# Loop products of a three-block decoder split into 64-partition pairs that alternate between the two halves of TensorE's rows

## The chip, the core and the metric

One core of one Trainium2 chip. The metric is the device time of one launch in microseconds, the median of the runs. Engines are named as in the profile: PE is TensorE (PEld its weight loads), DVE is VectorE, ACT is ScalarE, POOL is GpSimd, SP is SyncE, which here only issues DMAs.

## What is computed

A decoder layer over B = 8 sequences of S = 56 rows of D = 128, each with its own context of 1500 rows of 96. Three blocks, each followed by a residual sum and a layer norm: kernelised self attention, cross attention with 16 heads over the context, and a gated feed-forward of 384. Cut to the middle block, which takes nearly all the time:

```python
q = x @ Wq                     # (8, 56, 16 x 64)
k = context @ Wk               # (8, 1500, 16 x 64)
v = context @ Wv
sim = einsum('bhid,bhjd->bhij', q, k) * 64 ** -0.5
attn = softmax(sim, axis=-1)
out = einsum('bhij,bhjd->bhid', attn, v)
x = layernorm(x + out @ Wo + bo)
```

## The kernel before

The weights of the keys are folded into the queries and those of the values into the output projection, so that a sequence's cross attention works on the raw context: 896 queries (16 heads x 56 rows) of 96 numbers against 1500 context rows of 96. float32 values are split into a high and a low part of the type float32r, and each product is the sum of three: high x high, low x high, high x low.

After a setup of about 57 us (self attention, folded weights, queries of all sequences) a loop runs over the 8 sequences `b`. Buffers alternate by `par` = b modulo 2. A sequence has KT = 12 tiles `t` of KP = 125 context rows. In a tile:

- **Scores.** `scores(g, t, par, half)` runs for each half of the queries (448 columns) three products into a bank of `sc[t % 2]`: `ct_hi` x `q_hi`, `ct_lo` x `q_hi`, `ct_hi` x `q_lo` over 97, 96 and 96 partitions. `ct_*` is the transposed context; row 96 of `ct_hi` holds ones and row 96 of `q_hi` the negative row maxima, so that the first product subtracts the maximum.
- **Exponents.** ACT computes exp twice, into `p_full` and `p_hi`; DVE computes `p_lo` = `p_full` - `p_hi`.
- **Sums.** `sum_step` runs, two tiles later, three products per half of 125 partitions into `acc` (`cn_*` is the context as it lies, with a column of ones). After tile 11 `acc` is copied to `u`, in tile 1 of the next sequence, by ACT, one half after the other.

Between these, PE prepares the next sequence and finishes earlier ones at places that `ring_plan` fixes; all go through two banks `mx`, a ring (`ring(slot)` waits until the bank is free again). The preparation: transposes of the context in tiles 0 and 1 (4 units of 3 tiles); 21 products of 500 columns (`max_scores`) in tiles 2 to 9, whose maxima DVE reduces (`chunk_max`, L1039); in tile 10 `maxrow`, a transpose of the 7 columns of negative maxima, which DVE copies (L1048) and SP sends by a DMA into row 96 of `q_hi` (`place_maxima`, L464). The finish, once for two sequences, in every second sequence (a pair): the output projection `out` (24 PE instructions, tile 7), layer norm, `x2T`, `gate` and `up` (tiles 9 and 10), `down` (tile 11).

The normaliser of a sequence travels behind `collect`: row 96 of `u` by DMA to `sums`, a reciprocal on DVE, two DMAs through memory to `rsum_all`, products on POOL, and DMAs into `u_norm`, on which `out` waits.

Each engine runs its instructions in the order written; between engines there are semaphores. PE waits on no semaphore of its own in this loop.

## Time and profile before

| | |
|---|---|
| median of 3 runs | 371.32 us (371.21 to 372.09) |
| the profiled execution, its own time | 371.55 us |
| its span | 369.7 us |
| PE busy | 358.6 us, 97% |
| DVE busy | 273.2 us, 74% |
| ACT busy | 226.5 us, 61% |
| chain that ended last | PE 81%, DMA 5%, issue 5%, POOL 4% |

The span runs from the first to the last instruction; 1.85 us of the profiled execution's time lie around it. Busy time is the union of an engine's instructions. A matmul's start is recorded, its end is modelled and holds the pipeline's latency, so consecutive matmuls overlap in the rows: what one costs is the distance between starts. A released wait shows as idle time in front of an instruction, with what ended it.

### The profile page before, as it was taken

What the parts mean: (1) busy time and instruction counts of PE and PEld (TensorE: products, weight loads), DVE (VectorE), ACT (ScalarE), POOL (GpSimd) and SP (SyncE); (2) the same over time, 40 slices, a digit from 0 to 9 for tenths busy, and PEclk for the clock granted to TensorE, in tenths of its full rate; (3) what the DMA queues carried; (4) which work ended last, traced back from release to release, by engine and by line L of the source; (5) the groups of instructions that cost most, each with busy time, mean ns of one, the idle gap of its engine ahead of it and who ended that gap; (6) DMA issues with size and microseconds to landing.
All of it is one profiled execution on the core that took longest, in us unless ns stands there. A gap on an engine that the chain in (4) does not pass through costs nothing.

```text
span 369.7 us, 6659 instructions
## 1 busy us (share of the span) xinstructions
PE 358.6 (97%) x2029; PEld 300.3 (81%) x2029; DVE 273.2 (74%) x451; ACT 226.5 (61%) x326; POOL 118.7 (32%) x211
## 2 busy tenths in 40 slices
PE   8979997999999999999999999999999999999995
PEld 6859656888888888888888888888888888888884
DVE  3696886986798779776987697778986886654543
ACT  2785658656765676357656864466667664577710
POOL 6196402141217213605080408022634072003001
PEclk9999999999999999999999999999999999999999
DMA  7723001000012001200110012000210010002000
GB/s 206 205 74 85 4 0 64 0 0 2 1 39 82 2 0 43 78 0 0 36 45 38 0 38 60 21 2 1 57 62 0 2 55 0 0 3 72 2 1 9
DMA packets 16451, 12.86 MB, mean 35 GB/s; under 512 B 8816, under 2 KB 14440, under 8 KB 16432
## 3 DMA queue, kind: packets, MB, share of 16 engines
q1 hardware_dynamic: 15436, 11.48, 10.9%
q10 hardware_dynamic: 996, 1.14, 1.0%
q8 instruction: 11, 0.18, 0.2%
q14 instruction: 8, 0.07, 0.1%
HBM read 10.31 MB, written 0.25 MB: 29 GB/s over the span
## 4 chain that ended last, share of the span: by engine, by line
PE 81%; DMA 5%; issue 5%; POOL 4%; ACT 2%; SPq 2%; DVE 1%; POOLq 0%; DVEq 0%; ACTq 0%
PE acc L1284 31%; PE sc L1284 31%; PE mx L1284 14%; DMA rsum_all<-rsum_dram 2%; PE mx L1370 2%; DMA u_norm<-u 2%; SPq L483 2%; POOL phi L548 1%; DMA rsum_dram<-rsums 1%; POOL cn_lo L583 1%; DVE max_part L1039 1%; POOL u L593 1%; ACT p_full L796 0%; POOL x_sb L553 0%; ACT q_all L670 0%
## 5 line engine op out<-in xcount | busy, mean ns | idle before, releaser
L796 ACT ACTIVATE p_full<-sc 125x896 f32<-125x896 f32 x95 | 87.4, 920 | 99.1 <-PE sc L1284 98.8
L1056 DVE TENSOR_TENSOR p_lo<-p_full,p_hi 125x896 fp32r<-125x896 f32 x95 | 105.0, 1106 | 18.8 <-ACT p_hi L801 17.6
L1039 DVE TENSOR_REDUCE max_part<-mx 128x1 f32<-128x500 f32 x147 | 96.0, 673 | 18.0 <-PE mx L1284 16.1
L801 ACT ACTIVATE p_hi<-sc 125x896 fp32r<-125x896 f32 x95 | 86.7, 913 | 0.0
L1284 PE MATMUL acc<-p_hi,cn_hi 125*97 125x448 f32 x192 | 72.7, 378 | 0.0
L1284 PE MATMUL sc<-q_hi,ct_hi 97*125 97x448 f32 x192 | 72.2, 376 | 0.0
L1284 PE MATMUL sc<-q_hi,ct_lo 96*125 96x448 f32 x192 | 70.5, 367 | 0.0
L1284 PE MATMUL acc<-p_lo,cn_hi 125*97 125x448 f32 x192 | 70.2, 366 | 0.0
L1284 PE MATMUL sc<-q_lo,ct_hi 96*125 96x448 f32 x192 | 70.1, 365 | 0.0
L1284 PE MATMUL acc<-p_hi,cn_lo 125*97 125x448 f32 x192 | 70.1, 365 | 0.0
L1284 PE MATMUL mx<-ct_hi,q_hi 96*128 96x500 f32 x153 | 59.5, 392 | 0.7 <-ACT ct_hi L746 0.7
L574 POOL TENSOR_TENSOR q_lo<-q_all,q_hi 96x224 fp32r<-96x224 f32 x32 | 29.7, 958 | 60.3 <-DVE q_hi L1114 55.9
L583 POOL TENSOR_TENSOR cn_lo<-ctx_nat,cn_hi 125x96 fp32r<-125x96 f32 x96 | 44.3, 496 | 12.6 <-issue 12.6
L1284 PEld LDWEIGHTS sc<-q_hi,ct_lo 96*125 96x125 f32 x192 | 36.1, 188 | 4.3
L593 POOL TENSOR_TENSOR u<-u,rsum_all 96x224 f32<-96x224 f32 x14 | 10.5, 770 | 90.1 <-DMA rsum_all<-rsum_dram 90.1
L1284 PEld LDWEIGHTS sc<-q_hi,ct_hi 97*125 97x125 f32 x192 | 35.6, 186 | 4.6
L1284 PEld LDWEIGHTS sc<-q_lo,ct_hi 96*125 96x125 f32 x192 | 36.0, 188 | 3.3
L1284 PEld LDWEIGHTS acc<-p_hi,cn_lo 125*97 125x97 f32 x192 | 31.5, 164 | 8.8
L1284 PEld LDWEIGHTS acc<-p_lo,cn_hi 125*97 125x97 f32 x192 | 31.1, 162 | 7.8
L1284 PEld LDWEIGHTS acc<-p_hi,cn_hi 125*97 125x97 f32 x192 | 31.3, 163 | 4.7 <-issue 0.2
L1284 PEld LDWEIGHTS mx<-ct_hi,q_hi 96*128 96x128 f32 x153 | 28.6, 188 | 6.3 <-DVE ct_lo L925 1.0
L601 POOL TENSOR_TENSOR rstd<-ve,minus_half 128x1 f32<-128x1 f32 x8 | 4.4, 548 | 70.4 <-DVE ve L1072 70.4
(246 smaller groups left out, 388.8 us busy)
## 6 DMA issues: line engine op xcount, KB each, us to landing
ctx_nat<-in_ctx_dram SPq DMA_DIRECT2D x8, 562.5 KB
rsum_all<-rsum_dram SPq DMA_DIRECT2D x7, 336.0 KB, 3.0
u_norm<-u SPq DMA_DIRECT2D x14, 56.0 KB, 2.1
wq_nat<-in_L_xattn_Wq_dram ACTq DMA_DIRECT2D x1, 512.0 KB, 5.2
wo_nat<-in_L_xattn_Wo_dram SPq DMA_DIRECT2D x1, 512.0 KB, 7.7
u_norm<-u SPq DMA_DIRECT2D x14, 28.0 KB, 2.0
wk_nat<-in_L_xattn_Wk_dram ACTq DMA_DIRECT2D x1, 384.0 KB, 4.0
wv_nat<-in_L_xattn_Wv_dram SPq DMA_DIRECT2D x1, 384.0 KB, 6.3
```

The source lines that it names most:

```text
L483: sp.dma_start(u_norm[at:at + rows, c::3, par, 0:S], u[row:row + rows, :].rearrange("c (k r i) -> c r k i", r=4, i=S)[:, r]).then_inc(move ...
L548: done("pool", pool.tensor_scalar(phi[:, 0, j], phi[:, 0, j], SELF_EPS, None, ALU.add), ("eps", j))
L574: last = pool.tensor_tensor(q_lo[par][:, cols], q_all[:, b, cols], q_hi[par][0:C, cols].bitcast(F32), ALU.subtract)
L583: last = pool.tensor_tensor(cn_lo[par][:, n, 0:C], ctx_nat[:, par, n], cn_hi[par][:, n, 0:C].bitcast(F32), ALU.subtract)
L593: last = pool.tensor_tensor(u_heads[:, r], u_heads[:, r], r_heads[:, r], ALU.mult)
L601: pool.tensor_tensor(rstd2[:], ve2[:], minus_half[:, 0:1], ALU.pow).then_inc(rstd_ready, 1)
L796: act.activation(p_full[t % 2][:].rearrange("k (s q) -> k s q", s=2), sc[t % 2][0:KP, :, 0:QH], ACT.Exp)
L801: act.activation(p_hi[t % 3][:].rearrange("k (s q) -> k s q", s=2), sc[t % 2][0:KP, :, 0:QH], ACT.Exp).then_inc(phi_ready, 1)
L1039: dve.tensor_reduce(max_part[:, j, c:c + 1], mx[at % 2][:, 0:KC], AX.X, ALU.max).then_inc(mx_freed, 1)
L1056: dve.tensor_tensor(p_lo[t % 3][:], p_full[t % 2][:], p_hi[t % 3][:].bitcast(F32), ALU.subtract).then_inc(plo_ready, 1)
L1284: return pe.matmul(dst, lhsT, rhs, start=start, stop=stop, skip_group_check=True)
L1370: last = pe.transpose(mx[unit % 2][0:C, KP * n:KP * n + KP], ctx_nat[:, par, 3 * unit + n], ident[0:KP, 0:KP])
```

## The change

Every product of the loop, except in the last tiles, is split by partitions: one part reads partitions 0 to 63 (`LOW`), one partitions 64 and up (`HIGH`), and the parts are written in an order in which LOW and HIGH alternate and two neighbours write different banks.

- **Scores.** The 289 partitions of a half's three products are packed into five parts instead of six: rows 64 to 95 of high x high and of high x low together fill one HIGH part (rows 96 to 127 of `ct_hi` and `q_lo` become copies), and for the second half of the queries the low part of high x high moves to HIGH (`k_low`, `q_low`, copies). Both halves take ten parts. The maximum now is row 96 of `q_hi` against ones in row 96 of `ct_lo`.
- **Order of a tile.** `first_scores` (6 parts), `second_sums` of tile t-3 (6), `second_scores` (4), `first_sums` of tile t-2 (6). Before a second group PE waits for a semaphore of its own, which the last part of the first group raises, since a bank changes from one half of the partitions to the other.
- **Maxima.** Each is a LOW part of 64 and a HIGH part of 33 partitions, four parts later, behind a wait for the LOW part (`max_begun`). Places in tiles 2 to 10 (`LONE_PLACES`, `PAIR_PLACES`).
- **Tile 0.** The scores are in three groups, and only the second waits for the maxima's DMA. `maxrow` moves from tile 10 to tile 11.
- **Transposes, gates, down** are halved likewise; `down` gives two partial sums that DVE adds.
- **Copies.** SP sends four kinds of copies in SBUF per sequence (`copy_halves`), after the maxima's DMA and ahead of the DMA of the row sums.
- **collect** is shared: ACT copies one half, DVE the other. POOL zeroes one partition of 6272 elements in the setup.

```diff
+LOW, HIGH = slice(0, 64), slice(64, 128)
+FIRST, SECOND_SUMS, SECOND, FIRST_SUMS, PLACES = 10, 20, 30, 40, 50
...
-        for u, at in enumerate([(0, 0), (0, 2), (1, 0), (1, 2)]):
+        for u, at in enumerate([(0, 21), (0, 22), (1, 31), (1, 32)]):
...
-        plan[(10, 3)] = ("maxrow", None)
+        plan[(11, 11)] = ("maxrow_begin", None)
+        plan[(11, 21)] = ("maxrow", None)
...
+            def copy_halves(b, par):
+
+                sp.wait_ge(qhi_ready, b + 1)
+                copy_queries(par)
+                sp.wait_ge(cthi_ready, TU * b + 2)
+                copy_keys(par, (0, 1), keys_begun)
+                sp.wait_ge(cthi_ready, TU * b + TU)
+                copy_keys(par, (2, 3), keys_copied)
+                copy_low_keys(par)
...
+                done("pool", pool.memset(q_all[C:C + 1, 1:B], 0.0), "q_zero")
...
+            def max_low(b, par, slot, at, j, c):
 
                 ring(slot)
                 pe.wait_ge(qhi_ready, b + 1)
-                pe.wait_ge(cthi_ready, TU * (b + 1))
-                mm(mx[at % 2][:, 0:KC], q_hi[par][0:C, 128 * j:128 * j + 128],
-                   ct_hi[par][0:C, KC * c:KC * c + KC]).then_inc(mx_filled, 1)
...
+                pe.wait_ge(cthi_ready, TU * b + (2 if c == 0 else TU))
+                mm(mx[at % 2][:, 0:KC], q_hi[par][LOW, 128 * j:128 * j + 128], ct_hi[par][LOW, KC * c:KC * c + KC],
+                   True, False).then_inc(max_begun, 1)
+
+            def max_high(b, par, at, landed, j, c):
+
+                pe.wait_ge(max_begun, len(MAXES) * (b - 1) + MAXES.index((j, c)) + 1)
...
+                rows = slice(64, C + 1)
+                mm(mx[at % 2][:, 0:KC], q_hi[par][rows, 128 * j:128 * j + 128], ct_hi[par][rows, KC * c:KC * c + KC],
+                   False, True).then_inc(mx_filled, 1)
...
+                def first_scores(t):
+                    begin_max(t, FIRST)
+                    scores_high(t, par, 1, 0)
+                    scores_low(t, par, 0, 0)
+                    scores_high(t, par, 1, 1)
+                    if t == 0:
+                        scores_low(t, par, 0, 1).then_inc(scores_begun, 1)
                         return
...
+                    scores_low(t, par, 0, 1)
+                    end_max(t, FIRST)
+                    scores_low(t, par, 0, 2)
+                    scores_high(t, par, 1, 2).then_inc(scores_begun, 1)
+
+                def second_scores(t):
+                    pe.wait_ge(scores_begun, KT * b + t + 1)
+                    scores_high(t, par, 0, 0)
+                    scores_low(t, par, 1, 1)
...
+                def second_sums(t, of, of_par, at):
+                    begin_max(t, at)
+                    pe.wait_ge(sums_begun, KT * b + t - 2 if of != KT - 1 else KT * b)
+                    part_sum(of, of_par, 0, True, 0)
+                    part_sum(of, of_par, 1, False, 0)
...
+                    if t == 1 and not first:
+                        second_sums(t, KT - 1, 1 - par, FIRST_SUMS + 5)
```

What stands on PE in tile 3 of the first sequence before, from the sums of tile 1 on (a row is a line, an operation, what it writes and reads, columns, and its waits):

```order
L1284 MATMUL mx<-ct_hi,q_hi 128x500 [waits cthi_ready,qhi_ready,mx_freed]
L1284 MATMUL sc<-q_hi,ct_hi 125x448
L1284 MATMUL sc<-q_hi,ct_lo 125x448
L1284 MATMUL sc<-q_lo,ct_hi 125x448
L1284 MATMUL mx<-ct_hi,q_hi 128x500 [waits cthi_ready,qhi_ready,mx_freed]
L1284 MATMUL acc<-p_hi,cn_hi 97x448 [waits plo_ready]
L1284 MATMUL acc<-p_hi,cn_lo 97x448
L1284 MATMUL acc<-p_lo,cn_hi 97x448
```

The same kind of stretch now, in tile 4 of the first sequence: first scores with a maximum, then the second sums with the next one begun (LOW and HIGH have the same names here):

```order
L1368 MATMUL mx<-ct_hi,q_hi 128x500 [waits qhi_ready,cthi_ready,mx_freed,phi_ready]
L1368 MATMUL sc<-q_lo,ct_hi 125x448
L1368 MATMUL sc<-q_hi,ct_hi 125x448
L1368 MATMUL sc<-q_low,k_low 125x448
L1368 MATMUL sc<-q_hi,ct_lo 125x448
L1368 MATMUL mx<-ct_hi,q_hi 128x500 [waits keys_begun1,max_begun]
L1368 MATMUL sc<-q_lo,ct_hi 125x448
L1368 MATMUL sc<-q_hi,ct_lo 125x448
L1368 MATMUL mx<-ct_hi,q_hi 128x500 [waits cthi_ready,qhi_ready,mx_freed]
L1368 MATMUL acc<-p_hi,cn_hi 97x448 [waits sums_begun]
```

A maximum has become two instructions, and the second stands behind a wait for the first, four instructions on. On SP, in the loop, the copies now stand between the maxima's DMA and the row sums:

```order
L495 DMA q_hi<-max_row 1x7x128 [waits maxrow_ready]
L514 REGISTER_ALU
L500 DMA q_lo<-q_hi 32x896 [waits qhi_ready]
L501 DMA q_low<-q_hi 64x448
L516 ISA
L506 DMA ct_hi<-ct_hi 32x750 [waits cthi_ready]
L518 REGISTER_ALU
L506 DMA ct_hi<-ct_hi 32x750 [waits cthi_ready]
L510 DMA k_low<-ct_hi 64x1500
L532 ISA
L533 DMA sums<-u 112x1x8 [waits u_ready]
```

Before, the row sums' DMA (L476) followed the maxima's (L464) directly.

## Rows read from the trace of the kernel before

**Rows 1.** The page: the span, and each engine's busy time, share and instructions.

```profile
span 369.7 us, 6659 instructions
...
PE 358.6 (97%) x2029; PEld 300.3 (81%) x2029; DVE 273.2 (74%) x451; ACT 226.5 (61%) x326; POOL 118.7 (32%) x211
```

**Rows 2.** Stretches of the span: length, busy time per engine (PE, PEld, DVE, ACT, POOL), PEclk, DMA.

```profile
127.06:168.00 40.94, 40.82 (x225) 34.93 (x222) 31.72 (x52) 25.05 (x33) 12.52 (x21) 1.00 0.10 28
168.00:203.70 35.70, 35.70 (x181) 30.12 (x179) 29.44 (x43) 23.76 (x31) 14.16 (x22) 1.00 0.10 31
...
321.30:350.00 28.70, 28.70 (x142) 24.36 (x141) 13.85 (x14) 20.80 (x27) 4.07 (x5) 1.00 0.09 25
```

**Rows 3.** Timeline of PE in tile 2: start, duration, line, operation, operands.

```profile
133.58 0.39 PE L1284 MATMUL mx<-ct_hi,q_hi 96*128 96x500 f32 x1
133.81 0.36 PE L1284 MATMUL sc<-q_hi,ct_hi 97*125 97x448 f32 x1
134.01 0.37 PE L1284 MATMUL sc<-q_hi,ct_lo 96*125 96x448 f32 x1
...
134.42 0.39 PE L1284 MATMUL mx<-ct_hi,q_hi 96*128 96x500 f32 x1
```

**Rows 4.** Timeline of PE where a sequence starts: transposes, then scores.

```profile
126.82 0.48 PE L1370 MATMUL mx<-ident,ctx_nat 125*96 125x125 f32 x3
127.06 0.45 PE L1284 MATMUL sc<-q_hi,ct_hi 97*125 97x448 f32 x1
127.34 0.37 PE L1284 MATMUL sc<-q_hi,ct_lo 96*125 96x448 f32 x1
```

**Rows 5.** Timeline of PE in the setup: products of 64 partitions, two heads side by side.

```profile
37.51 0.26 PE L1284 MATMUL acc<-qp,wkT 64*96 64x112 f32 x1
...
37.61 0.26 PE L1284 MATMUL acc<-qp,wkT 64*96 64x112 f32 x1
...
51.57 0.44 PE L1284 MATMUL sc<-qp,wkT 64*96 64x336 f32 x1
51.58 0.72 PE L1284 MATMUL mx<-qp,wkT 64*96 64x336 f32 x2
51.86 0.44 PE L1284 MATMUL sc<-qp,wkT 64*96 64x336 f32 x1
```

**Rows 6.** Timeline of DVE in tile 2, beside the product of 133.58.

```profile
134.01 0.68 DVE L1039 TENSOR_REDUCE max_part<-mx 128x1 f32<-128x500 f32 x1 [0.52 <-PE mx L1284]
134.60 1.08 DVE L1056 TENSOR_TENSOR p_lo<-p_full,p_hi 125x896 fp32r<-125x896 f32 x1
```

**Rows 7.** Timeline of PE, PEld and ACT where PE waited for ACT in the first sequence.

```profile
61.71 0.51 ACT L746 ACTIVATE ct_hi<-mx 96x375 fp32r<-96x375 f32 x1
...
62.33 0.19 PEld L1284 LDWEIGHTS mx<-ct_hi,q_hi 96*128 96x128 f32 x1 [1.01 <-DVE ct_lo L925]
62.36 0.46 PE L1284 MATMUL mx<-ct_hi,q_hi 96*128 96x500 f32 x1 [0.66 <-ACT ct_hi L746]
...
62.66 0.36 PE L1284 MATMUL sc<-q_hi,ct_hi 97*125 97x448 f32 x1
```

**Rows 8.** Timeline of PE and SP at the turn of the maxima.

```profile
200.29 0.27 PE L1386 MATMUL mx<-ident,max_neg 128*7 128x128 f32 x1
200.97 0.81 SPq L464 DMA_DIRECT2D q_hi<-max_row  x1
```

**Rows 9.** DMA issues by line: count, KB each, us from issue to landing.

```profile
sums<-u SPq DMA_DIRECT2D x7, 3.5 KB, 2.0
```

**Rows 10.** Timeline of DVE and PE between the row sums and the output projection.

```profile
139.91 0.19 DVE L1061 RECIPROCAL rsums<-sums 112x8 f32<-112x8 f32 x1
150.35 1.83 PE L1284 MATMUL mx<-wvo,u_norm 128*128 128x128 f32 x14
```

**Rows 11.** Timeline of POOL in the setup.

```profile
4.72 1.34 POOL L543 MEMSET ct_hi<- 1x1500 f32 x1
...
16.80 1.51 POOL L548 TENSOR_SCALAR phi<-phi 128x512 f32<-128x512 f32 x1 [9.21 <-ACT phi L684]
```

More of the change, by code:

```diff
@@ L755, in collect @@
             def collect(b):
-                last = isinstance(b, int) and b == B - 1
-                if not last:
-                    act.wait_ge(pv_done, KT * (b + 1))
+                act.wait_ge(pv_done, KT * (b + 1))
                 act.wait_ge(unorm_ready, b + 1)
@@ L797, in work @@
                                    ACT.Exp)
-                    if (t, 2) in plan and plan[(t, 2)][0] == "transpose":
-                        context_hi(b + 1, 1 - par, base + number[(t, 2)], plan[(t, 2)][1])
+                    if t == 1 and not (isinstance(b, int) and b == 0):
+                        collect(b - 1)
                     wait(act, pv_done, g - 2)
@@ L884, in _ @@
             sequence_loop(act, work)
-            collect(B - 1)
+            collect_last()
             for c in range(HC):
@@ new lines, in turn_x2_begin, with turn_x2 @@
+            def turn_x2_begin(pair, slot, at):
+                ring(slot)
+                pe.wait_ge(out_steps, out_step(pair, "x2"))
+                pe.sem_inc(pe_waited, 1)
+                pe.transpose(mx[at % 2][:, LOW], x2[LOW, :], ident[LOW, LOW]).then_inc(x2T_begun, 1)
+            def turn_x2(pair, at):
+                pe.wait_ge(x2T_begun, pair + 1)
+                pe.sem_inc(pe_waited, 1)
+                pe.transpose(mx[at % 2][:, HIGH], x2[HIGH, :], ident[HIGH, HIGH]).then_inc(mx_filled, 1)
@@ new lines, in gates_step, with gates_begin @@
+            def gates_step(gate_at, gate_rows, up_rows, first):
+                for c in range(HC):
+                    cols = slice(128 * c, 128 * c + 128)
+                    mm(mx[gate_at % 2][:, cols], ffnT[gate_rows, 0, c], x2T[gate_rows, :], first and c == 0, not first)
+                    last = mm(mx[1 - gate_at % 2][:, cols], ffnT[up_rows, 1, c], x2T[up_rows, :], first and c == 0, not first)
+                return last
+            def gates_begin(pair, slot, at):
+                ring(slot + 1)
+                pe.wait_ge(out_steps, out_step(pair, "x2T"))
+                gates_step(at, LOW, HIGH, True).then_inc(gates_begun, 1)
@@ new lines, in gates_end, with down_halves @@
+            def gates_end(pair, at):
+                pe.wait_ge(gates_begun, pair + 1)
+                gates_step(at, HIGH, LOW, False).then_inc(mx_filled, 2)
+            def down_halves(pair, slot, at):
+                ring(slot + 1)
+                pe.wait_ge(out_steps, out_step(pair, "hid"))
+                for c in range(HC):
+                    mm(mx[at % 2][:, 0:D], hidT[LOW, c], ffnT[LOW, 2, c], c == 0, c == HC - 1)
+                    last = mm(mx[1 - at % 2][:, 0:D], hidT[HIGH, c], ffnT[HIGH, 2, c], c == 0, c == HC - 1)
+                last.then_inc(mx_filled, 2)
@@ L1450, in sum_step @@
                     pe.wait_ge(plo_ready, KT * b + t + 1)
-                    if t == 0:
-                        pe.wait_ge(nat_ready, b + 1)
-                if t == 0:
-                    wait(pe, u_ready, 2 * b - 1 + part if not (isinstance(b, int) and b == 0) else 0)
                 context_sum(t, par, part)
@@ L1474, in work, with others @@
-                first = isinstance(b, int) and b == 0
-                for t in range(KT):
-                    extra(t, 0)
-                    g = KT * b + t
+                def others(t, begin, end):
+                    for p in range(begin, end):
+                        if (t, p) not in plan:
+                            continue
+                        (kind, what), at = plan[(t, p)], number[(t, p)]
+                        if kind == "context_begin":
+                            context_begin(b + 1, 1 - par, base + at, what, landed)
+                        elif kind == "transpose" and what % 2 == 0:
+                            context_end(b + 1, 1 - par, what)
+                        elif kind == "maxrow_begin":
+                            turn_maxima_begin(b + 1, base + at, at)
+                        elif kind == "maxrow":
+                            turn_maxima(b + 1, at)
+                        elif kind == "x2T_begin":
+                            turn_x2_begin(pair, base + at, at)
+                        elif kind == "x2T":
+                            turn_x2(pair, at)
+                        elif kind == "gates_begin":
+                            gates_begin(pair, base + at, at)
+                        elif kind == "gate":
+                            gates_end(pair, at)
+                        elif kind == "down":
+                            down_halves(pair, base + at, at)
+                        elif kind == "out":
+                            output(kind, pair, base + at, at)
```

302 lines of the change are left out of this document (221 added, 81 removed).

## The prediction

> **What bounds the kernel now.** First the page: PE is busy 358.6 of 369.7 us, DVE 273.2, ACT 226.5 [rows 1]. An average over stages doesn't say which wait ends last, so next the stretches of single sequences [rows 2]: in a sequence without output (a lone one) PE is busy 35.70 of 35.70 us, in one with output 40.82 of 40.94, in the last 28.70 of 28.70; DVE is busy 29.44, 31.72 and 13.85 in them, ACT at most 25.05. PEclk is 1.00, the level of 2.4 GHz. So PE sets the time in every stretch of the loop, and the time of a sequence is a sum of distances between PE's starts. They are in tile 2 [rows 3]: 133.81 to 134.42 are three products of 448 columns, 0.203 us each; a maximum's product of 500 takes 133.58 to 133.81, 0.23. Where three transposes stand, they take 0.24 (126.82 to 127.06) and the next product 0.28, 0.08 more than usual [rows 4]. For a lone sequence: 144 x 0.203 = 29.2, 21 x 0.23 = 4.8, four groups of transposes at 0.32 = 1.3, together 35.3 against 35.70 measured. The sum holds, so the same sum can be made for the changed kernel.
>
> **What a pair costs.** 448 columns at 2.4 GHz are 0.187 us; a product of 97 or 125 partitions takes 0.016 more. The trace has LOW and HIGH neighbours in the setup [rows 5]: of the parts of 336 columns one starts at 51.57 and its neighbour at 51.58, the next pair at 51.86. So they run side by side, 0.285 apart. That type takes two passes of a column (336 x 2 / 2.4 = 0.280), so a pair costs its columns and about 0.005; for 112 columns 0.10 against 0.093 (37.51 to 37.61). For a pair of 448 of the other type no row exists: below it is bounded by the bare columns, 0.187, above by today's distance, 0.203. I take 0.190, since the rows of pairs are near their columns.
>
> The Trainium skill, TensorE: Matmul & The Clock Gate (Part 3, the mechanism and the span model), says products in different row groups start about 4 ns apart and end in order, one duration for all; the setup rows agree (0.01 us between 51.57 and 51.58). By it a pair would be 0.191, the same sum.
>
> **The products.** Sums keep six slots (12 parts), scores go from six to five. A tile without maxima: 12 x 0.203 = 2.44 before, 11 x 0.190 = 2.09 after. Per sequence 29.2 - 25.1 = 4.1 us less. That is the whole gain.
>
> **What the maxima give back.** A maximum adds one LOW and one HIGH part. Written out (LOW begins 0; neighbours can't start ahead of the one in front): the maximum's LOW part 0 to 0.21, the next LOW parts from 0.21 and 0.40; the HIGH part of the maximum could start at 0.40, and the group would take 0.80, 0.23 more than one without. But it waits for the LOW part to be complete. When is a product of 500 complete for who waits? The one of 133.58 ends at 133.97, 0.39 after its start, and DVE starts on it 0.04 later [rows 3, 6]. And how fast is PE after a release? ACT ends at 62.22, the weight load starts at 62.33, the product at 62.36, and the next only at 62.66, 0.30 later and not 0.23 [rows 7]. So behind a true wait PE needs 0.11 to react, 0.03 from weights to product, and 0.07 for the weight load that is no longer hidden. For the maximum: 0.39 + 0.04 + 0.03 + 0.07 = 0.53 against 0.40, a stall of 0.13 us if PE reacts to itself as fast as DVE did, 0.20 at the 0.11 shown. Below it is zero, if the reaction on its own semaphore is quicker and the weights, which go to the half of the array that stands idle, are loaded meanwhile. I take 0.08, between 0 and 0.13: both sides have one row for them and none decides. A maximum then costs 0.31 instead of 0.23: 21 x 0.08 = 1.7 us per sequence.
>
> **Other waits on itself.** Between groups of one bank stand six parts, three pairs, 0.57 us; the hand-over needs 0.37 for the last product to complete (its duration in [rows 3]) and 0.14 as above. It fits. At two places it doesn't: tile 2 has no second sums, so its second scores stand right behind the first; in tile 1 the second sums of tile 11 stand right behind the first. Each 0.51 - 0.19 = 0.3, together 0.7 us per sequence.
>
> **The turn of the maxima.** Before: transpose at 200.29, DMA issued 200.97 [rows 8]. A DMA of the same 3.5 KB lands 2.0 after its issue [rows 9]; so 2.7 us, plus, now, one p_lo of 1.08 [rows 6] that DVE does ahead of the copy: 3.6. From the transposes in tile 11 to the second group's third part PE has 4 + 6 + 4 + 6 + 2 parts, 11 pairs = 2.1, and two groups of transposes, 0.65: 2.75. In a lone sequence 0.7 us stay open (bounds 0 to 1.5); in one with output `down` fills them (six plain products of two passes, at least 0.64).
>
> **The rest.** Transposes: the context's as before, since each half has half the columns; the maxima's transpose becomes two with two switches, +0.3. DVE gets one half of `u` and the second addition of `down`, some 0.6 per sequence on 29.44; it stays under PE's 34, but in tiles with three maxima (3 x 0.59, the distance of 134.01 to 134.60, and 1.08: 2.85 us) it is close to PE's 3.0, and the ring of two banks can cost 0.2. SP's copies: some 0.8 MB per sequence; the row sums' DMA lands behind them, 2 to 4 us later. The reciprocal on them waits in DVE's order anyway: the sums are complete before the scores of tile 2, which stand at 133.81 [rows 3], the copy (448 columns twice, about p_lo's 1.08) and the DMA's 2.0 bring them to about 137, and the reciprocal comes at 139.91, behind tile 3 [rows 9, 10]. So some 3 us of delay are hidden. The memset of 6272 elements on POOL: 1.34 us for 1500, hence 5.6, in front of a POOL that is idle 9.21 us [rows 11]: nothing. Without that cover it would delay the self attention by as much.
>
> **Sum.** Lone sequence: -4.1 + 1.7 + 0.7 + 0.7 + 0.3 + 0.2 = -0.5, three of them. With output: the same without 0.7, and 0.1 less for `down`: -1.3, three. The last (no maxima, no preparation): 11 tiles of scores at 0.27, 10 of sums at 0.08, less 0.7: -3.1. The first, whose tiles 0 to 2 wait for ACT and DVE: -0.2. Together -1.5 - 3.9 - 3.1 - 0.2 = -8.7 us. The profiled execution of 371.55 becomes 362.8; it lies 0.2 above the median, so **362.5 us**.
>
> **Rivals.**
> - *The hand-over is hidden.* Of the 0.08 nothing remains: 147 maxima x 0.08 = 11.8 less, 351; with the waits of tiles 1 and 2 hidden too 346. For it: LOW still streams a product, so PE is never empty as it was at 62.33. Against it: PE's order, in which the weight load stands behind the wait [rows 7]. The same page of the Trainium skill (The mechanism) says that a weight load of another row group is pulled ahead of products in flight; by that rule this rival holds. No row shows it across a wait.
> - *The hand-over costs more than it brings.* This is the one on the other side. From 0.08 + 8.8 / 147 = 0.14 us a maximum the kernel isn't faster, and the rows give 0.13 to 0.20. At 0.20: 147 x 0.12 = 17.6 more, 380. For it: every number in it is a row. Against it: the reaction of 0.11 is to ACT's signal; to PE's own it may be less.
> - *The new bound is the normaliser.* `out` waited already for its DMA: the product starts at 150.35 after SP's chain from 139.91, 10.4 us [rows 10]. If the copies push the reciprocal past tile 3 or the tiles shrink to 2.8, `out`, one place later, waits 1 to 3 us, three times: with the forecast 366 to 371. Its own place, behind the first sums of tile 7, gives 1.3 us back.
> - *Pairs of this type don't overlap fully.* At 0.203 a pair: 7 x 132 x 0.013 + 2 = 14 more, 376. If they didn't overlap at all, a sequence would be 60 us. Against both: [rows 5]. A switch of the array between 128 and 64 rows occurs only around `out`, 0.08 each as at [rows 4], nothing.
>
> **Chances.** The forecast's own case, 356 to 369: 0.40. Hidden hand-over, 344 to 356: 0.25. Dear hand-over, 369 to 382: 0.20. Normaliser, 363 to 371: 0.08. Pairs at 0.203 or worse, 374 and up: 0.07. The range 346 to 381 leaves out about 1.5 in 10. Within 0.3% (1.1 us, about what a measurement of this kernel can tell from no change) is 370.2 to 372.4: 0.07, from the ends of the second, third and fourth case. Faster: 0.65. Slower: 0.28.
>
> **What would show it.** In the changed profile, in a tile without maxima, LOW and HIGH neighbours start within 0.02 us and pairs 0.19 apart; ten score parts a tile. Behind a maximum's LOW part its HIGH part starts 0.45 to 0.5 later (0.40 if hidden, 0.5 or more if dear). In tiles 1 and 2 a gap of 0.3; in tile 0 one on the maxima's DMA in lone sequences only. A lone sequence of 35.2 us, the last of 25.6. Wrong I'd be, if pairs stand at 0.203 or more, if DVE is busy over 95% of a sequence and ends PE's waits, or if `out` waits for over 1 us.

## The result, and the profile after

The changed kernel takes 396.64 us (median of 5 runs, 395.57 to 402.36) against 372.09 for the kernel before on the same chip; the ratio is 1.066, interval 1.061 to 1.071. It is slower by 24.6 us, where 8.8 less were forecast, and it lies outside the range. The profiled execution takes 400.05 us, its span is 398.3. Executions of one kernel scatter by up to 4% with the clock that was granted, so a part is judged below by the rows of its profile, and by the ratio, which uses the fast executions alone, only where that is large.

The page after, first its span and busy times, then the granted clock over 40 slices, the queue that brings instructions, and the chain of work:

```profile
span 398.3 us, 9557 instructions
...
PE 369.1 (93%) x3256; PEld 303.3 (76%) x3256; DVE 279.1 (70%) x461; ACT 224.3 (56%) x319; POOL 118.1 (30%) x213
...
PEclk9998998999999999996999999988999999999999
...
q8 instruction: 34, 0.56, 0.6%
...
PE 62%; issue 16%; DMA 7%; DVE 7%; ACT 3%; POOL 3%; SPq 1%; DVEq 0%; POOLq 0%; ACTq 0%
```

PE has 3256 products where [rows 1] has 2029, and was not always busy. "issue" holds 16% of the chain. PEclk has dips below 9 early on and in the middle of the loop, and the page before has 11 packets of instructions where this one has 34. The stretches by sequence, to hold against [rows 2] (a lone sequence, one with output, the start of the next lone one, its rest):

```profile
96.60:133.00 36.40, 35.62 (x336) 29.91 (x335) 29.34 (x43) 23.84 (x31) 11.71 (x20) 1.00 0.21 54
133.00:177.55 44.55, 42.64 (x397) 34.63 (x393) 32.01 (x51) 25.59 (x33) 12.30 (x21) 1.00 0.17 45
181.00:187.80 6.80, 6.80 (x53) 5.69 (x54) 2.62 (x4) 2.27 (x4) 3.11 (x4) 0.57 0.23 53
187.80:219.30 31.50, 31.18 (x289) 26.33 (x285) 26.46 (x38) 20.25 (x26) 8.33 (x16) 1.00 0.19 51
```

A lone sequence is 0.7 us longer than before, one with output 3.6. The last takes 27.8 us from its first product of the scores to its last one (350.09 to 377.89) where it took 28.1 before (320.97 to 349.06): 0.3 less. Between 177.55 and 181.00 stands a hole, behind it a stretch at clock 0.57. PE's timeline at the hole:

```profile
176.82 0.73 PE L1368 MATMUL mx<-ffnT,hidT 64*128 64x128 f32 x10
181.00 0.73 PE L1368 MATMUL sc<-q_lo,ct_hi 64*125 64x448 f32 x1 [3.45 <-issue]
...
182.64 0.58 PE L1368 MATMUL acc<-p_hi,cn_lo 61*97 61x448 f32 x2
183.02 0.59 PE L1368 MATMUL acc<-p_lo,cn_hi 61*97 61x448 f32 x2
```

PE waits 3.45 us for nothing that the profile shows. The last product ahead is `down` of a sequence with output, the next the first of the loop's next turn: the place is the branch back of PE's `Fori`. A second hole of 3.41 us stands at the other branch that is taken (263.90 to 267.31). [rows 2] has none. Behind it pairs stand 0.38 apart (182.64, 183.02): the clock has fallen to its lower level, 1.2 GHz.

The pairs themselves, where nothing waits ("x2" is a LOW and a HIGH part):

```profile
346.02 0.37 PE L1368 MATMUL acc<-p_hi,cn_hi 61*97 61x448 f32 x2
346.22 0.37 PE L1368 MATMUL acc<-p_hi,cn_lo 61*97 61x448 f32 x2
346.42 0.37 PE L1368 MATMUL acc<-p_lo,cn_hi 61*97 61x448 f32 x2
```

They run side by side as forecast, but 0.20 apart and not 0.19: no less than the whole products of [rows 3].

A ruler for what follows is the distance between ACT's `p_full` of tile 0 of one sequence and of the next, in us, from ACT's timelines ("written out" is the first experiment). In the changed kernel that mark falls 1 to 2 us later behind a sequence's start on PE, so the first sequence is too long by it and the last too short; the rest can be compared:

```
sequence       0      1      2      3      4      5      6      7 (to its last tile)
before       34.46  35.61  40.90  35.74  40.88  35.75  40.49  27.40
changed      37.46  36.46  49.78  36.49  49.72  36.41  43.68  25.94
written out  36.07  36.45  44.18  38.07  44.15  37.87  43.65  25.87
```

### The profile page after: what moved, and what is told of

Read it like the earlier page. It is cut to its first block, busy times and chain, and to the rows that moved or that the text cites. A ratio compares the mean times of both kernels' runs of the same rounds, so it can differ in the third digit from the quotient of the medians.

```text
span 398.3 us, 9557 instructions
## 1 busy us (share of the span) xinstructions
PE 369.1 (93%) x3256; PEld 303.3 (76%) x3256; DVE 279.1 (70%) x461; ACT 224.3 (56%) x319; POOL 118.1 (30%) x213
## 4 chain that ended last, share of the span: by engine, by line
PE 62%; issue 16%; DMA 7%; DVE 7%; ACT 3%; POOL 3%; SPq 1%; DVEq 0%; POOLq 0%; ACTq 0%
PE acc L1368 23%; PE sc L1368 22%; PE mx L1368 14%; DMA ctx_nat<-in_ctx_dram 4%; DVE p_lo L1127 3%; ACT p_hi L874 2%; DMA q_hi<-max_row 2%; DVE max_part L1110 2%; DMA rsum_all<-rsum_dram 1%; POOL cn_lo L652 1%; POOL phi L617 1%; POOL u_norm L665 1%; ACT q_all L739 0%; POOL rstd L670 0%; DVE max_row L1119 0%
## 5 line engine op out<-in xcount | busy, mean ns | idle before, releaser
L1368 PE MATMUL sc<-q_hi,ct_lo 64*125 64x448 f32 x382 | 133.4, 378 | 1.4 <-DMA q_hi<-max_row 1.4
L1368 PE MATMUL sc<-q_lo,ct_hi 64*125 64x448 f32 x382 | 122.5, 391 | 8.4 <-issue 6.9
L1368 PE MATMUL mx<-ct_hi,q_hi 64*128 64x500 f32 (+2 forms) x300 | 123.3, 425 | 6.3 <-DVE max_part L1110 3.5
L1368 PE MATMUL acc<-p_lo,cn_hi 64*97 64x448 f32 (+2 forms) x376 | 89.9, 368 | 0.0
L1368 PE MATMUL acc<-p_hi,cn_hi 61*97 61x448 f32 (+2 forms) x376 | 85.6, 382 | 0.7 <-DVE p_lo L1127 0.3
L1368 PE MATMUL acc<-p_hi,cn_lo 61*97 61x448 f32 (+2 forms) x376 | 82.4, 368 | 0.0
L1368 PEld LDWEIGHTS mx<-ct_hi,q_hi 64*128 64x128 f32 (+2 forms) x300 | 55.3, 185 | 29.8 <-DVE max_part L1110 14.6
L1368 PEld LDWEIGHTS sc<-q_hi,ct_lo 64*125 64x125 f32 x382 | 69.7, 188 | 4.9 <-DMA q_hi<-max_row 2.5
L1368 PEld LDWEIGHTS sc<-q_lo,ct_hi 64*125 64x125 f32 x382 | 61.9, 188 | 14.0 <-issue 7.2
L1368 PEld LDWEIGHTS acc<-p_lo,cn_hi 64*97 64x97 f32 (+2 forms) x376 | 45.9, 162 | 2.5
```

The source lines that it names most:

```text
L1368: return pe.matmul(dst, lhsT, rhs, start=start, stop=stop, skip_group_check=True)
```

## The experiments

Fifteen kernels.

### The branch back

**The changed kernel, PE's loop written out.**

```diff
-            sequence_loop(pe, work)
+            sequence_loop(pe, work, True)
+            if unroll:
+                for k in range(3):
+                    work(2 * k + 1, 1, per * k + PREP_SLOTS, True, None, k + 2)
+                    work(2 * k + 2, 0, per * k + 2 * PREP_SLOTS, True, k, k + 2)
```

> The changed kernel with TensorE's loop over the sequences written out as straight code; the other engines keep their loop, and every instruction, its data and its order are those of the changed kernel. Theory A (TensorE waits for its own code when it branches back to the loop's start, because the body of the changed kernel, 696 products against 378 of before, is too long to be still at hand): both idle stretches of 3.4 us put down to issue go, and with them the two stretches of 6.8 us at half clock behind them, so 2 x (3.4 + 3.4) = 13 to 14 us less: 382 to 384 us. Theory B (the stops come from a wait of the data, or from the length of the program, not from the branch): no change, 395 to 397 us, or slower, since the straight program is longer still. In both the pairs stay 0.205 us apart.

Measured: 389.97 us (386.90 to 391.02), ratio 1.051 (1.048 to 1.054); the profile has a span of 385.1 and clock 1.00 throughout. That is theory A, with less gained than the 13 to 14 us expected: both holes are gone, but part of them comes back as a wait that they had covered. A row of PE right behind the old place:

```profile
178.57 0.23 PE L1462 MATMUL mx<-ident,ctx_nat 61*96 61x61 f32 x1 [1.71 <-DVE ct_lo L1002]
```

The first transposes need both banks of `mx`; DVE, still behind with `down`'s layer norm, frees them late. Sequences 2 to 5 together are 8.1 us shorter by the ruler; the other 5 of 13.2 lie in the setup (3.6) and in sequence 0 (1.4). The changed kernel's profile has 3.4 us of half clock in each, which this execution didn't have; at half the pace that is at most 1.7 each, and the rest of the setup's part stays open.

**The kernel before, written out** (the same edit).

> The kernel before with TensorE's loop written out in the same way, as a control. Theory A: its loop shows no idle stretch at the branch, so writing it out changes nothing, 371 to 373 us, within 0.3%. Theory B (straight code is dearer by itself, since all of it has to be brought in): slower than 373 us by the stops it then shows.

Measured: 372.03 us, ratio 1.003 (0.999 to 1.006). Straight code costs nothing by itself. Its trace also gives the size of an instruction: 4399 records on PE and 17 packets of 16 KB, and the changed kernel written out has 7148 and 28, so 255 to 259 records go into a packet, about 64 bytes each.

**The kernel before with 720 increments.**

```diff
+                    if not isinstance(b, int):
+                        for _ in range(30):
+                            pe.sem_inc(pad, 1)
```

> The kernel before, its TensorE loop body made as long as that of the changed kernel by 720 increments of an unused semaphore, 30 ahead of each tile; no product and no wait is changed. Theory A (a loop body this long isn't still at hand when TensorE branches back): an idle stretch of about 3.4 us at each of the two branches, with half clock behind it in some of them, so 371 + 7 to 371 + 14 us, beside whatever the increments cost themselves inside the tiles. Theory B (the stop has to do with what the changed kernel waits for): no idle stretch at the branches; only the cost of the increments, spread over all tiles.

Measured: 589.89 us, ratio 1.58. The time is a miss, since the increments weren't cheap: 30 of them stop PE for 1.97 us in the tile shown, 0.066 each, and the clock falls again and again (mean 0.83).

```profile
116.87 0.73 PE L1285 MATMUL sc<-q_hi,ct_hi 97*125 97x448 f32 x1 [1.97 <-issue]
```

At the branches it does answer. Its body is 1671 records on PE from one branch to the next, yet no packet of instructions comes between 221.8 and 538.5 us, and the two branches back (239.84 and 386.80) take 0.24 and 0.22 us. In the changed kernel, whose body is 1708, they take 3.65 and 3.61. So a body 2% shorter than the changed kernel's was held, against theory A as far as length goes. Since the pace here is so different, length was added once more, by products in parts.

**The kernel before, products of scores and sums in two parts.**

```diff
-                last = mm(dst, cn_hi[par][:, t], p_lo[t % 3][:, cols], False, t == KT - 1)
+                last = split(dst, cn_hi[par][:, t], p_lo[t % 3][:, cols], False, t == KT - 1)
+                mm(dst[:, 0:QH // 2], lhsT, rhs[:, 0:QH // 2], start, stop)
+                return mm(dst[:, QH // 2:QH], lhsT, rhs[:, QH // 2:QH], start, stop)
```

> The kernel before, with every product of the scores and of the context sums of all tiles but the last one's sums issued as two of 224 columns instead of one of 448. The probe showed 0.1033 for such a half and 0.2038 for the whole, so the columns themselves cost 0.4 us a sequence more, 3 us in all. The loop's body grows from 378 to 666 products, close to the changed kernel's 696, and nothing else changes. Theory A (a body this long isn't at hand at the branch back): an idle stretch of about 3.4 us at both branches, part of them with half clock behind, 371.4 + 3 + 7 to 14 = 381 to 388 us. Theory B (the stops come from the changed kernel's waits): no such stretch, 374 to 375 us.

Each second part begins a sum of its own in the bank, so this kernel loses terms of the sums; that bears on its values, not on the length of its loop. Measured: 383.84 us (381.08 to 388.42); the profile's span is 380.1 at clock 0.997. The time alone would have spoken for theory A, but the profile has no hole at either branch: the sequences are 1.0 to 1.4 us longer each, not 0.4, and a tile without anything else is 2.55 instead of 2.46. The counts in the expectations (1429 here, 1536 for the changed kernel, some 1600 below) are lower than what the trace has on PE between two branches, 1527, 1708 and 1707. The body of 1527 is not too long.

**The same with thirds and split maxima, 1707 records in the body, as many as in the changed kernel** (the second part here continues the sum that the first has begun).

```diff
-                split(dst, ct_lo[par][:, keys], q_hi[par][0:C, cols], False, False)
+                thirds(dst, ct_lo[par][:, keys], q_hi[par][0:C, cols], False, False)
```

> The kernel before with its products of scores and sums in two or three parts and its maxima in two, at the pace of the kernel with two parts, so that the loop's body has 756 products and some 1600 instructions, more than the changed kernel's 1536 and the 1429 of the version with two parts alone, which had no stop. Theory P: the body passes what is kept, stops of about 3.4 us at the branches, 385 to 395 us. Theory S (the stop belongs to the changed kernel's own copies or waits, not to the length): none, 378 to 382 us.

Measured: 412.14 us, ratio 1.104. The parts cost more than expected (a plain tile is 2.78, and 385 to 395 us had been expected), but the holes are there, in a kernel that has none of the change's waits or copies. The branches take 3.40 and 3.37 us; PE's idle time is shorter, 1.73 and 1.66, as the products issued ahead of the branch (183.67) ran on behind it:

```profile
185.23 0.37 PE L1284 MATMUL acc<-p_lo,cn_hi 125*97 125x224 f32 x2
187.33 0.52 PE L1380 MATMUL mx<-ident,ctx_nat 125*96 125x125 f32 x3 [1.73 <-issue]
```

**The changed kernel, its loop moved by 64 and by 128 instructions.**

```diff
             keep_warm(8)
+            for _ in range(64):
+                pe.sem_inc(pad, 1)
```

> The changed kernel with 64 increments of an unused semaphore near the start of TensorE's program, where it waits for the first weights anyway. They move the loop by 4 KB in the program and cost up to 4 us once. Theory P (code comes in blocks of 16 KB ahead of the engine; whether the loop's start is still at hand at the branch is decided by whether one more block is fetched before the branch): the stops of 3.4 us come with a fetch shortly before the branch and are missing where there is none, so their number can change with the shift and from run to run, 388 to 402 us. Theory Q (every branch back over this body costs its 3.4 us): both stops stay in every profile, 397 to 402 us.

> The same with 128 increments, 8 KB, up to 8 us once, most of them in setup and told apart by the starts of the sequences. Theory P: the two branches show 0 to 2 stops, each with a fetch within a few us before it. Theory Q: two stops of 3.4 us.

Measured: 406.12 and 405.84 us; tile 0 starts 5 us later with 64 and 14 later with 128, where at most 4 and 8 had been expected, so the loop of the second is the faster one. Moved by 64 the holes are 3.60 and 3.21. Moved by 128 both are gone (the branches take 0.24 and 0.22 us), and only the wait of the written-out kernel stands there:

```profile
197.85 0.23 PE L1457 MATMUL mx<-ident,ctx_nat 61*96 61x61 f32 x1 [1.60 <-DVE ct_lo L997]
```

The difference is seen at the instruction queue (packets of 16 KB, MB, share) between 160 and 270 us. First the changed kernel, then moved by 128, then before in two parts, then with thirds:

```profile
q8 instruction: 13, 0.21, 0.8%
```

```profile
q8 instruction: 2, 0.03, 0.1%
```

```profile
q8 instruction: 1, 0.02, 0.1%
```

```profile
q8 instruction: 11, 0.18, 0.6%
```

Where the body stays at hand, nothing is fetched while it is run again, and no hole stands at the branch. Where a branch stalls, the packets then come all along. The length alone doesn't decide: two bodies of 1707 and 1708 records stall, 1527 and 1671 don't, and the one of 1708 doesn't when it lies 8 KB further on. The place alone doesn't either: the version with maxima last (below) has the changed kernel's length and place, no hole at its first branch and one at its second. There a packet comes 1.0 us ahead of the branch that stalls (259.4 and 260.44), none in the 12 us ahead of the other; in the changed kernel one comes 1.0 us ahead of the first (175.8 and 176.77). But the kernel in two parts has one 1.6 us ahead of its first branch and the one moved by 128 has one 6.2 us ahead, and neither stalls. So the length, the place in the 16 KB blocks and how far the fetching has got all count near the edge; what decides in a run stays open.

The Trainium skill, Runtime: NRT & Kernel Launch (Instruction fetch mechanics), says that code comes in blocks of 16 KB ahead of the sequencer and that a taken branch to a place outside what is held waits for a DMA; the runs agree. Its warning on branches speaks of a window of two blocks. That the runs don't bear out: 1671 records, 6.5 blocks, were held, and the measurement decides. By that window the kernel before, 951 records or 3.7 blocks, would have stalled too, and it doesn't, so the rule would not have told the two kernels apart. The same section gives TensorE a store of 2048 instructions, eight blocks. An estimate from that figure: a body of 6.7 blocks touches seven or eight of them by its place, and with one fetched ahead that makes eight or nine. That would fit the edge seen here; no run tests it.

### The price of a pair

**Blocks of products behind the changed kernel's work.**

```diff
+            for n in range(24):
+                part(n, QH, False)
+                part(n, QH, True)
...
+                part(n, 432, False).then_inc(probe_begun, 1)
+                part(n, QH, True)
+                part(n, 424, False)
+                pe.wait_ge(probe_begun, n + 1)
+                part(n, 432, True)
```

> The changed kernel with TensorE's loop written out and, behind all of its work, blocks of the fp32r products of the context sums on resident data, one kind after the other: whole products (125 rows) of 448, 224 and 112 columns, pairs on partitions 0 to 63 and 64 to 124 of the same sizes, products of one half alone, and a group of the form of a maximum with and without its wait for its first part. Only the distances inside it are read, not the time. Theory E (a product costs its columns and about 0.017 us of its own, whether whole or in a pair): whole and pair both 0.204 at 448 columns, 0.11 at 224, 0.064 at 112. Theory F (the prediction's step: a pair costs its columns and almost nothing, and the 0.205 of the changed kernel comes from the waits and the order around it): pairs at 0.190, whole at 0.204. The group with the wait: 0.54 from first to second part of the maximum against 0.41 without.

Two of its stretches, 9.60 us of whole products of 448 and 4.48 us of pairs (the count takes in those that run into the stretch):

```profile
386.20:395.80 9.60, 9.60 (x49) 1.00 0.00 0
...
398.84:403.32 4.48, 4.48 (x46) 1.00 0.02 4
```

Distances between starts, each over 21 or more, from the record of PE:

```
columns            448      224      112
whole            0.2038   0.1033   0.0859
pair             0.2040   0.1031   0.0858
one half alone   0.2037   0.1032
```

Theory E holds where it says that a pair costs what a whole product does; its 0.017 a product is wrong, since 224 columns take 0.103. Half the columns save 0.1005 us, so a column of this type costs 0.449 ns (at clock 1.00), not the 0.417 of 2.4 GHz; only 0.003 us a product don't depend on it. Whole or half of the array is the same. The setup's pairs [rows 5] are of the type that takes two passes, and their price couldn't be carried over. Below, 112 columns don't come under 0.086.

The block with a wait takes 0.888 us a group and without 0.781, so a hand-over costs 0.107 there. From a whole product of 224 columns to the first pair it is 0.191, then 0.281 to the second pair; on the way back from pairs to whole products of 448 it is 0.294 and 0.282. One change of the array costs about 0.165 us in all, twice the 0.08 taken.

### The maxima

**The second part of each maximum at its group's end.**

```diff
-                    end_max(t, at)
                     part_sum(of, of_par, 0, False, 2)
                     part_sum(of, of_par, 1, True, 2).then_inc(sums_begun, 1)
+                    end_max(t, at)
```

(In the kernel the last two parts also change places.)

> The changed kernel with the last step of each maximum (rows 64 to 127) moved from the middle of its group to the group's end, so that the products that follow the first step of the maximum on its half of the array are two and not one, and 0.06 us or more of its wait for the first step is covered. Theory C (the wait of a maximum's second step for its first costs what the prediction took, 0.08 us each): 21 maxima x 7 sequences x 0.08 = 12 us if all of the wait goes; since the waits stay partly, 4 to 12 us less, 385 to 393 us. Theory D (the wait is no loss, because the other half of the array runs ahead meanwhile and the two meet again later): within 0.5 us of the changed kernel, 396 to 397 us.

Measured: 390.29 us (384.42 to 396.03), ratio 1.040 (1.033 to 1.047). Not what it seems: this profile lacks one hole. A lone sequence is 35.92 against 36.46, and the one with output 44.69. That is 0.5 less in a lone sequence and nothing in one with output that can be compared, where theory C wanted up to 1.7 in each.

**The same, written out.**

> Both edits together. If they are independent, the two gains add: with theories A and C 370 to 380 us, with A and D 382 to 384 us. A sum well short of the two would say that the wait at the maxima lies in the time that the half clock already costs.

Measured: 387.00 us (385.62 to 388.80) beside 389.97. Lone 35.76 against 36.45, with output 44.60 against 44.18: 0.7 less and 0.4 more. C falls as the account of the loss; a small gain from the order is left in lone sequences.

**Whole maxima.**

```diff
-                mm(mx[at % 2][:, 0:KC], q_hi[par][LOW, 128 * j:128 * j + 128], ct_hi[par][LOW, KC * c:KC * c + KC],
-                   True, False).then_inc(max_begun, 1)
+                mm(mx[at % 2][:, 0:KC], q_hi[par][0:C, 128 * j:128 * j + 128], ct_hi[par][0:C, KC * c:KC * c + KC]).then_inc(mx_filled, 1)
```

> The changed kernel with its loop written out, and each maximum as one product over 96 rows, as in the kernel before, instead of one on rows 0 to 63 and one on 64 to 96; all the rest stays in pairs. The wait of the second part for the first is gone; in its place the array has to change from pairs to a whole product and back. Theory C (the self-wait costs 0.08 a maximum and a change of the array 0.08 or less twice): between 12 us less and no change, 375 to 387 us at full clock. Theory D (the wait is mostly hidden, and the changes cost 0.08 twice): 12 us more, 397 to 400 us.

Measured: 424.02 us, ratio 1.135 (1.117 to 1.153), worse than either theory. A tile with two maxima is 3.44 instead of 2.72, so 0.36 more for each; PE around one:

```profile
111.16 0.37 PE L1374 MATMUL sc<-q_hi,ct_lo 33*125 33x448 f32 x1
...
111.46 0.49 PE L1374 MATMUL mx<-ct_hi,q_hi 96*128 96x500 f32 x1
111.88 0.44 PE L1374 MATMUL acc<-p_hi,cn_hi 61*97 61x448 f32 x2
112.16 0.36 PE L1374 MATMUL acc<-p_hi,cn_lo 61*97 61x448 f32 x2
```

0.30 + 0.42 + 0.28 where 0.20 + 0.23 + 0.20 stand without a change: two changes of the array, 0.37. Maxima in parts were right.

**VectorE reads half of each maximum.**

```diff
-                dve.tensor_reduce(max_part[:, j, c:c + 1], mx[at % 2][:, 0:KC], AX.X, ALU.max).then_inc(mx_freed, 1)
+                dve.tensor_reduce(max_part[:, j, c:c + 1], mx[at % 2][:, 0:KC // 2], AX.X, ALU.max).then_inc(mx_freed, 1)
```

> The changed kernel with its loop written out, and VectorE's reduction of each maximum reading only the first 250 of its 500 columns (the loop's maxima are then those of half the keys): 0.35 us instead of 0.6. TensorE's work is the same. Theory R (where three maxima stand in a tile, the first part of the one in front of the scores waits until VectorE has freed a bank, 0.38 us each, and in the sequences with output more): tiles with three maxima shrink from 3.33 to 2.95 between the exponentials, and in the sequences with output tiles 8 and 9 by 1 us together: 4 x 1.2 + 3 x 2.2 = 11 us less at full clock, 375 to 378 us. Theory C (the second part's wait for the first costs 0.08 each): no change beyond 0.5 us, 386 to 388 us.

Measured: 381.58 us (380.83 to 383.33), ratio 1.024, beside 389.97. Tiles with three maxima fall from 3.33 to 3.07, a lone sequence from 36.45 to 35.31, one with output from 44.18 to 42.50. Theory R holds. The sum came out short of the 11 us expected: a tile with three maxima gained 0.26 and not 0.38, a new wait of 1.2 us, `out` on its DMA, appeared in sequence 6, and this profile has half clock in places (mean 0.979). The loss at the maxima is the ring of two banks together with the time that VectorE takes to free them; a third bank was not tried. In the written-out kernel, PE and then DVE around a maximum ahead of the scores:

```profile
103.11 0.39 PE L1374 MATMUL mx<-ct_hi,q_hi 64*128 64x500 f32 x1
...
103.67 0.39 PE L1374 MATMUL mx<-ct_hi,q_hi 33*128 33x500 f32 x1
103.75 0.50 PE L1374 MATMUL acc<-p_lo,cn_hi 64*97 64x448 f32 x2
104.18 0.46 PE L1374 MATMUL mx<-ct_hi,q_hi 64*128 64x500 f32 x1
104.18 0.47 PE L1374 MATMUL sc<-q_lo,ct_hi 64*125 64x448 f32 x1
104.48 0.36 PE L1374 MATMUL sc<-q_hi,ct_hi 64*125 64x448 f32 x1
```

```profile
102.40 1.09 DVE L1133 TENSOR_TENSOR p_lo<-p_full,p_hi 125x896 fp32r<-125x896 f32 x1 [0.32 <-ACT p_hi L880]
103.41 1.36 DVE L1116 TENSOR_REDUCE max_part<-mx 128x1 f32<-128x500 f32 x2
```

HIGH follows LOW at 103.67, 0.56 behind 103.11, but the HIGH half did two parts of a sum meanwhile (103.26, 103.46), 0.2 apart: nobody waited. The maximum of 104.18 needs the bank that DVE reads from 103.41 to 104.09, behind a `p_lo` of 1.09. It comes 0.43 behind 103.75, and the next pair 0.30 behind it, as after the release in [rows 7]. The profile puts no idle time there, since PE's modelled ends cover it; only the distances show it. A tile with two maxima is 2.72, and 11 x 0.204 + 2 x 0.227 = 2.70: no stall. The third costs 0.61, and 0.38 of that is the ring.

**Maxima placed earlier in sequences with output.**

```diff
-               + sorted([(t, p) for t in range(3, 7) for p in (SECOND_SUMS, FIRST_SUMS)] + [(t, FIRST) for t in (3, 4, 6)])
-               + [(7, FIRST), (7, SECOND_SUMS)] + [(t, p) for t in (8, 9) for p in (FIRST, SECOND_SUMS, FIRST_SUMS)])
+               + sorted([(t, p) for t in range(3, 8) for p in (FIRST, SECOND_SUMS, FIRST_SUMS)])
+               + [(t, p) for t in (8, 9) for p in (FIRST, FIRST_SUMS)])
```

> The changed kernel with its loop written out, and in the sequences with output the maxima placed earlier: three in each of the tiles 3 to 7 and two in 8 and 9, instead of two in 5 and 7 and three in 8 and 9. Theory G (the waits of 0.3 to 0.8 us for VectorE in tiles 8 and 9 come from three maxima beside the output's work there): tiles 8 and 9 get shorter by 0.8 to 1.0 us together beyond the two products moved, 0.5 to 1.0 us per sequence with output, 1.5 to 3 us in all: 384 to 386 us at full clock. Theory H (VectorE is the bound there anyway, and the wait only moves to the tiles with three): 386 to 388 us.

Measured: 390.01 us (385.89 to 394.63) beside 389.97; two of the sequences with output are 43.35 instead of 44.18, the third 42.35 instead of 43.65. In the first, tiles 8 and 9 get 1.8 us shorter, 5 and 7 0.9 longer. That is G, 2.9 us in all. The median hides it: at clocks of 0.965 and 0.969 two executions take 394.63 and 393.39, at 0.991 and 0.986 the other two 385.89 and 386.62, and the profile has half clock in sequence 0 (38.93 against 36.07).

### The first tile, and pairs where nothing else stands

**Two groups in tile 0.**

```diff
-                        scores_low(t, par, 0, 1).then_inc(scores_begun, 1)
-                        return
+                        pe.wait_ge(maxrow_landed, 16 * (b + 1))
```

> The changed kernel with its loop written out, and the scores of the first tile in two groups as in all other tiles, so that the wait for the transfer of the maxima stands ahead of the first group's last part instead of inside the second group. Transfer bound: the wait moves ahead by some 1.8 us of products, so it grows from 0.35 to about 2 us, less what the third group costs by its own wait (0.3): 7 x 1.3 = 9 us more, 395 to 397 us at full clock. Rival: the third group's own wait and its extra place cost as much as they hide, no change, 386 to 389 us.

Measured: 394.82 us, ratio 1.058 (1.051 to 1.064). The wait on the DMA grows from 0.35 to 1.56, a lone sequence to 37.25, 0.8 more. Three groups are worth 0.8 a sequence, less than the 1.3 expected.

```profile
101.49 0.46 PE L1374 MATMUL sc<-q_lo,ct_hi 64*125 64x448 f32 x1 [1.56 <-DMA q_hi<-max_row]
```

**The kernel before with pairs in the last sequence alone.**

```diff
+                    if isinstance(b, int) and b == B - 1 and 2 <= t < KT - 1:
+                        final_tile(t)
+                        continue
```

> The kernel before, with pairs only in tiles 2 to 10 of the last sequence, where no maxima, transposes or output stand between them and no branch follows; its loop keeps the length it had. Four copies are issued once for it. From the changed kernel's last sequence (25.9 us between the exponentials of its first and last tile against 27.4): 1.2 to 1.5 us less, 369.9 to 370.3 us, ratio 0.996 to 0.997. Rival: the copies or the change of the array cost it, 371 to 372 us.

Measured: 371.46 us, ratio 0.997 (0.993 to 1.001). The last sequence is 26.49 by the ruler instead of 27.40: 0.9 are there, 0.4 are left in the span (369.3 against 369.7), and the time can't be told from no change. No version beats the kernel before.

## Why the prediction was wrong, point by point

- **What bounds the kernel.** It is PE's distances still, but holes at a branch were no term of their sum.
- **What a pair costs: 0.190.** This step failed. It is 0.204, the price of a whole product. Over some 1040 pair slots that is 14.6 us, which alone would have made 377, still inside the range and 5 us slower than before. The gain is one slot in twelve, 2.45 us a sequence, not 4.1. The rival "pairs at 0.203" had 0.07; the row of the same type and size was [rows 3], and the rows of another type [rows 5] were preferred to it.
- **The branch** had no step and no rival: two holes of 3.4 us, with half clock of 6.8 us behind each. Against the written-out kernel 8.1 us. Neither the sum nor the range had room for it, and it is this term with the ring below that carries the time out of the range.
- **The hand-over, 0.08 a maximum.** This step failed too: in the kernel the second part of a maximum waits for nothing that can be seen, though in the probe, with no other wait around, the hand-over costs 0.107. The rival "the hand-over is hidden" was right in its mechanism and far off in its time. LOW runs ahead of HIGH by 0.15, and two more parts of HIGH fill the time. What costs is the ring of two banks at the third maximum of a tile. Hand-over and ring stood at 1.7 and 0.2 us a sequence; the ring was put too low. With VectorE's reading halved, a lone sequence got 1.1 us shorter and one with output 1.7. That this is not far from the 1.9 of the two terms together is luck.
- **Own waits in tiles 1 and 2.** Right in mechanism and size: 0.42 to the waiting product and 0.31 to the next one, 0.3 more than two slots. Tile 2:

```profile
141.09 0.36 PE L1368 MATMUL sc<-q_hi,ct_lo 33*125 33x448 f32 x1
141.51 0.47 PE L1368 MATMUL sc<-q_lo,ct_hi 64*125 64x448 f32 x1
...
141.82 0.37 PE L1368 MATMUL sc<-q_lo,ct_hi 64*125 64x448 f32 x1
```

- **The turn of the maxima.** Right in place, behind sequences without output alone (98.74, 135.20, 221.47, 307.59): idle 0.30 to 0.37, with a distance of 0.74 to 0.79 instead of 0.2, so near 0.6 where 0.7 stood.
- **The rest.** The normaliser isn't the bound, as held. A change of the array is 0.165, not 0.08. For sequences with output, -1.3 became +3.3 even written out: 1.9 more than forecast are the pairs, 1.7 or more the ring, above all in tiles 8 and 9. The rest, about 1 us, is put down to DVE's work ahead of `down`, which no run took apart. These are DVE's waits in one of them, two maxima and `down`:

```profile
165.49 0.50 PE L1368 MATMUL mx<-ct_hi,q_hi 64*128 64x500 f32 x1 [0.34 <-DVE max_part L1110]
168.89 0.49 PE L1368 MATMUL mx<-ct_hi,q_hi 64*128 64x500 f32 x1 [0.54 <-DVE max_part L1110]
176.61 0.94 PE L1368 MATMUL mx<-ffnT,hidT 64*128 64x128 f32 x12 [0.27 <-DVE max_row L1119]
```

- **The sum.** 369.7 - 8.7 = 361.0 was the span forecast. Written out at full clock it is 385.1: 14.6 for the pairs and 9.5 else. By the ruler some 8 of these lie in the sequences with output and 3.1 in the lone ones behind two of them (38.07 and 37.87 beside 36.45); the other sequences came out some 1.6 better than forecast, pairs aside. The last sequence, for which 3.1 less stood in the sum, is 0.3 shorter. Then 8.1 for the branch and 5.1 in the setup and the first sequence, where half clock explains at most 3.4, make 398.3. How far the early half clock belongs to the change is open: kernels of both kinds show it in some executions.

## What to carry to other kernels

Take the price of an instruction from a row of the same type and size, even if it stands at the other end of the bounds; half an array costs what a whole one does. Count the instructions of a loop's body before it doubles, and look whether the instruction queue rests while the loop runs: where it did here, the code was at hand, and a branch took 0.25 us or less. Where an engine is shared by a ring, look at distances between starts, not at idle time alone.

## What the runs showed of the hardware that was not expected

- An fp32r column costs 0.449 ns at clock 1.00; products of 112 columns stand 0.086 apart, whole or in pairs.
- A change between 64-partition pairs and whole products costs 0.165 us, and twice that around a single one.
- An increment of a semaphore on PE costs 0.066 us where many stand together, and the granted clock was 0.83 in the mean of that kernel.
- On PE a loop of 1527 instructions (about 64 bytes each, from 7148 records in 28 packets of 16 KB) and one of 1671 ran again without fetching; one of 1707 fetched all along, and one of 1708 did either, by its place in the program and once from one branch to the next.
- A branch back of PE took 0.22 to 0.25 us where the body was held, and 3.4 to 3.8 where it wasn't.
